# Eight gathers in the middle of a DeepFM-like kernel: waiting on each other's landing in place of a gram round

## The chip, the cores and the metric

The kernel runs on one core of one Trainium2 chip. The metric is the device time of one execution in microseconds. A core has TensorE (matmuls; PE in the profile), VectorE (DVE), ScalarE (ACT), GpSimd (POOL) and SyncE (SP), each with its own queue of instructions in a fixed order, and 16 DMA engines that all queues share. Engines wait for each other by semaphores.

## The reference

A batch of 512 samples, each with 13 dense features and 26 indices. Field i's index picks a row of 64 numbers from table i. The 26 rows, all 325 products of two different rows (the upper triangle of a gram matrix) and the dense features form a vector of 2002, which goes through one dense layer with ReLU and a second one with a single output:

```
sparse_embed = emb_tables[field_idx[None, :], x_sparse]      # 512 x 26 x 64
z = sparse_embed.reshape(B, N_FIELDS * K)                    # 1664 numbers
gram = jnp.einsum('bik,bjk->bij', sparse_embed, sparse_embed)
inner = gram[:, iu, ju]                                      # 325 numbers, i < j
dnn_in = jnp.concatenate([x_dense, z, inner], axis=-1)       # 2002 numbers
h = jax.nn.relu(dnn_in @ w1 + b1)                            # w1: 2002 x 2002
out = jax.nn.sigmoid(h @ w2 + b2)
```

## The kernel before

**Tiling.** The batch is cut into four tiles `bt` of 128 samples. The 1664 gathered numbers are 13 tiles of 128 rows, in seven groups `g`: groups 0 to 5 hold four fields (two tiles), group 6 the last two fields (one tile). Three more tiles (13 to 15) hold the gram products, the dense features and the bias. The 2002 columns of w1 are two halves, each of two chunks of about 500 columns. One "product" is one row tile, one half of the columns and one batch tile: six matmuls, since every float32 is split into a rounded part and a rest (`x_hi`, `x_lo`, `w_hi`, `w_lo`) and three of the four cross terms are kept (line 1062). There are 136 products. Batch tiles 0 and 1 are done first (phase A, both halves), then 2 and 3 (B1 and B2, one half each).

**Gathers.** GpSimd's queue gathers embedding rows by indirect DMAs of 128 rows (line 819), 104 in all, in the order `ARRIVALS`: 28 arrivals, each one batch tile's rows of one group (four gathers, or two for group 6). Arrivals 0 to 13 belong to batch tiles 0 and 1, arrivals 14 and 15 are group 6 of tiles 2 and 3, arrivals 16 and 17 are group 0 of tiles 2 and 3, arrival 18 group 1 of tile 2, and so on; arrival 27 is the last. They land in a ring of `ER` = 5 buffers `E`, so arrival k waits until arrival k-5 has been transposed (`turned`). After each gather but the first four, GpSimd fills a small tile `pace` and waits for that fill (line 827); the loads of weight pieces 4 to 7 count these fills. Before arrival `PAUSE` = 16 GpSimd waits until `RESUME` = 4 gram rounds are done (line 817).

**From arrival to product.** VectorE transposes an arrival (`T`, line 942; group 6 by line 938 and a copy into `X24`), ScalarE rounds it (`x_hi`, line 869), VectorE takes the rest (`x_lo`, line 955), and TensorE may use it. ScalarE and VectorE also copy it, rearranged, into `ET` (lines 874 and 960), from which TensorE makes the grams: rounds 0 to 3 for batch tiles 0 and 1, rounds 4 to 7 for tiles 2 and 3 (line 1035). The grams are copied to `G` (lines 887 and 973), stored and fetched again in another order by SyncE's queue (`gram_dram`, `x_in`, lines 788 to 800), split like the rest (lines 861 and 955) and used by the products of tiles 13 to 15. Each gram round of tiles 2 and 3 needs the copying-out of the round before.

**Weights.** 64 pieces of half a megabyte are loaded by SyncE's queue into a ring of 5 (line 774); a load waits until the piece five places earlier has been split. ScalarE rounds a piece (`w_hi`, line 843), VectorE takes the rest (`w_lo`, line 925), into rings of 7.

**Order.** A planner in the same file (`make_orders`) walks through the work with estimated durations and writes out the order of each engine's queue: at each step TensorE takes, among the next six steps of a list, the first whose inputs the planner holds ready; ScalarE and VectorE take what is wanted soonest. `gather()` is its picture of GpSimd's queue. On the chip each engine then keeps to its written order.

Of the kernel before, what the change touches and what calls it, by code (L numbers as in the profile page):

```python
# [60 lines left out]
ER = 5  # L61
# [8 lines left out]
PATIENCE = 0.5  # L70
ET_REST = 0.13
LOOK = 0.5
PAUSE, RESUME = 16, 4
SOON = 4
GROUPS = P // 4
PER_BANK = 8
# [137 lines left out]
def make_orders():  # L214
# [32 lines left out]
    pool_at, queue_at = 3.6, 0.0  # L247
# [5 lines left out]
    e_landed, g_issued = [], []  # L253
# [11 lines left out]
    def gather():  # L265

        nonlocal pool_at
        while len(e_landed) < len(ARRIVALS):
            k = len(e_landed)
            if k >= ER:  # L270
                if ("turn", k - ER) not in done:
                    return
                pool_at = max(pool_at, done["turn", k - ER] + HOP)
            if k == PAUSE:
                if ("gram", RESUME - 1) not in done:
                    return
                pool_at = max(pool_at, done["gram", RESUME - 1] + HOP)
            for _ in range(GROUP_GATHERS[ARRIVALS[k][1]]):
                pool_at += 1.25 if k < 2 else 1.50
                g_issued.append(pool_at)  # L280
            e_landed.append(pool_at + (1.3 if k < 2 else 1.9))

# [23 lines left out]
    def update():  # L306

        nonlocal next_hi
        gather()
        while len(w_landed) < len(pieces):  # L310
            m = len(w_landed)
# [180 lines left out]
    while left or ready["act"] or ready["dve"]:  # L492
        engine = min(clock, key=lambda e: clock[e])
        others = min(clock[e] for e in clock if e != engine)
        if engine == "pe":
# [11 lines left out]
            _, at, best = min(soon)  # L507
# [19 lines left out]
        if near:  # L527
            at = min(ready[engine][op] for op in near)
# [79 lines left out]
def build(nc, dense_t, idx, base, emb, w1, w2, b2, out, gram_dram):  # L608
    with ExitStack() as ctx:
# [3 lines left out]
        def sem(name):  # L613
            return ctx.enter_context(nc.semaphore(name))
# [38 lines left out]
        paced = sem("paced")  # L653
# [3 lines left out]
        e_landed = [sem(f"e_landed{n}") for n in range(ER)]  # L657
# [149 lines left out]
        @block.gpsimd  # L807
        def _(pool):
            nc.gpsimd.memset(ones[:], 1.0).then_inc(ones_ready, 1)
            nc.gpsimd.memset(ET[:, :, :, FIELDS:Q, :], 0.0).then_inc(et_pad_ready, 1)  # L810
            pool.wait_ge(idx_ready, 1)
            at = 0
            for k, (bt, g) in enumerate(ARRIVALS):
                if k >= ER:
                    pool.wait_ge(turned, k - ER + 1)
                if k == PAUSE:
                    pool.wait_ge(gram_done, RESUME)
                for j in range(GROUP_GATHERS[g]):
                    nc.gpsimd.indirect_dma_start(  # L819
                        out=E[:, k % ER, j, :], out_offset=None, in_=emb_rows,  # L820
                        in_offset=bass.IndirectOffsetOnAxis(ap=row_idx[:, at:at + 1], axis=0))\
                      .then_inc(e_landed[k % ER], 16)
                    at += 1
                    if at == SOON:
                        pool.wait_ge(idx_ready, 2)
                    if at > SOON:
                        nc.gpsimd.memset(pace[:], 0.0).then_inc(paced, 1)  # L827
                        pool.wait_ge(paced, at - SOON)

        @block.scalar  # L830
        def _(act):
# [306 lines left out]
```

## Time and profile before

| | us |
|---|---|
| median of 3 runs | 216.36 |
| lowest and highest run | 214.12, 219.39 |
| the profiled execution's own time | 217.16 |
| its span, from the first to the last instruction | 214.8 |
| TensorE busy | 201.6 |
| VectorE busy | 146.8 |
| ScalarE busy | 129.8 |
| GpSimd busy | 126.7 |

All durations come from the one profiled execution. Its span is shorter than its time by 2.36 us, which lie around the first and last instruction. Matmuls are pipelined, so a matmul's duration (0.39 us) is longer than the step from one to the next (about 0.23 us). GpSimd's time for a gather is the time in which it writes the transfer's descriptors; the rows land later.

### The profile page before, as it was taken

To read this page: it belongs to the slowest core of one execution; us is meant where nothing else is said; L and a number is where in the kernel's file an instruction comes from. 1 tells how busy PE (TensorE), PEld (TensorE's weight loads), DVE (VectorE), ACT (ScalarE), POOL (GpSimd) and SP (SyncE) were. 2 spreads that over 40 slices of the span, in tenths; PEclk is the share of its full clock that TensorE was granted. 3 is DMA by queue.
4 is the path that set the end of the run, shared out by engine and by line. 5 is a ranking of instruction groups with operands and counts; after the bars stand their busy time and mean duration, and the time that the engine had idled before them with its cause. 6 is when DMAs were issued, how large, how long until landed. Compare 5 with 4: busy or idle time off the path is not lost.

```text
span 214.8 us, 3900 instructions
## 1 busy us (share of the span) xinstructions
PE 201.6 (94%) x1340; PEld 161.7 (75%) x1340; DVE 146.8 (68%) x345; ACT 129.8 (60%) x258; POOL 126.7 (59%) x210
## 2 busy tenths in 40 slices
PE   8789987999898999999999699999989999999994
PEld 8647865887686888877888588787768878787882
DVE  3577519288844868769479796877588488673473
ACT  2676235288937958978257745988697478442201
POOL 5778778788787877008788778887888300000000
PEclk9999997999999999999999999999999999999999
DMA  5686899968484832336887486789785727123100
GB/s 156 179 273 170 252 359 323 322 185 301 128 258 105 263 136 24 103 61 164 274 273 224 136 253 160 215 283 309 231 301 157 238 51 227 39 35 62 32 0 0
DMA packets 15388, 39.00 MB, mean 182 GB/s; under 512 B 3881, under 2 KB 5281, under 8 KB 15369
## 3 DMA queue, kind: packets, MB, share of 16 engines
q1 hardware_dynamic: 11688, 35.27, 51.5%
q0 software_dynamic: 3328, 3.41, 7.3%
q8 instruction: 10, 0.16, 0.3%
q10 hardware_dynamic: 353, 0.08, 0.2%
q14 instruction: 9, 0.07, 0.1%
HBM read 37.71 MB, written 0.69 MB: 179 GB/s over the span
## 4 chain that ended last, share of the span: by engine, by line
PE 43%; POOL 35%; issue 9%; DMA 6%; DVE 4%; ACT 1%; POOLq 0%; DVEq 0%; ACTq 0%
PE slot L1062 39%; POOL E L819 30%; DMA E<-emb,row_idx 6%; POOL pace L827 5%; PE slot L1035 4%; DVE G L973 1%; ACT w_hi L843 1%; DMA x_idx<-idx 1%; DVE x_lo L955 1%; DVE slot L999 1%; DVE T L942 0%; ACT x_hi L869 0%; DVE parked L964 0%; DVE w_lo L925 0%; ACT result L898 0%
## 5 line engine op out<-in xcount | busy, mean ns | idle before, releaser
L819 POOL DMA_INDIRECT E<-emb,row_idx x104 | 108.9, 1047 | 41.0 <-POOL pace L827 26.5
L1062 PE MATMUL slot<-w_hi,x_hi 128*128 128x500 f32 (+6 forms) x256 | 103.2, 403 | 8.4 <-DVE x_lo L955 7.8
L1062 PE MATMUL slot<-w_lo,x_hi 128*128 128x500 f32 (+6 forms) x256 | 100.3, 392 | 0.0
L1062 PE MATMUL slot<-w_hi,x_lo 128*128 128x500 f32 (+6 forms) x256 | 100.2, 391 | 0.0
L925 DVE TENSOR_TENSOR w_lo<-w_raw,w_hi 128x500 fp32r<-128x500 f32 (+6 forms) x128 | 80.0, 670 | 17.4 <-ACT w_hi L843 17.1
L843 ACT CAST w_hi<-w_raw 128x1000 fp32r<-128x1000 f32 (+6 forms) x64 | 65.3, 1029 | 28.9 <-DMA w_raw<-w 15.3
L1062 PEld LDWEIGHTS slot<-w_hi,x_hi 128*128 128x128 f32 (+3 forms) x256 | 48.6, 190 | 23.8 <-DVE x_lo L955 12.8
L1062 PEld LDWEIGHTS slot<-w_hi,x_lo 128*128 128x128 f32 (+3 forms) x256 | 48.6, 190 | 10.0
L1062 PEld LDWEIGHTS slot<-w_lo,x_hi 128*128 128x128 f32 (+3 forms) x256 | 48.8, 191 | 9.3 <-issue 0.2
L874 ACT COPY ET<-T 32x128 f32<-32x128 f32 (+4 forms) x90 | 32.5, 361 | 2.1
L942 DVE STREAM_TRANSPOSE T<-E 128x256 f32<-128x256 f32 x24 | 10.6, 442 | 18.4 <-DMA E<-emb,row_idx 18.3
L869 ACT CAST x_hi<-T 128x256 fp32r<-128x256 f32 x24 | 9.7, 406 | 19.1 <-DVE T L942 19.0
L827 POOL MEMSET pace<- 128x64 f32 x100 | 16.7, 167 | 0.1
L973 DVE COPY G<-slot 26x208 f32<-26x208 f32 x31 | 11.5, 370 | 5.4 <-PE slot L1035 4.4
L960 DVE COPY ET<-T 32x128 f32<-32x128 f32 (+3 forms) x54 | 14.0, 259 | 1.6
L887 ACT COPY G<-slot 26x208 f32<-26x208 f32 x33 | 10.7, 324 | 5.7 <-PE slot L1035 4.8
L955 DVE TENSOR_TENSOR x_lo<-T,x_hi 128x256 fp32r<-128x256 f32 x24 | 10.1, 422 | 3.9 <-ACT x_hi L869 3.8
L999 DVE SCALAR_TENSOR_TENSOR slot<-slot,w_all 128x500 f32<-128x500 f32 (+1 forms) x16 | 10.7, 690 | 2.3 <-PE slot L1062 2.1
L1035 PEld LDWEIGHTS slot<-ET 64*64 64x64 f32 x512 | 8.5, 135 | 3.4 <-issue 2.1
L1035 PE MATMUL slot<-ET 64*64 64x52 f32 x512 | 9.5, 221 | 0.5 <-DVE G L973 0.5
L955 DVE TENSOR_TENSOR x_lo<-x_in,x_hi 117x128 fp32r<-117x128 f32 (+2 forms) x12 | 3.4, 288 | 8.2 <-ACT x_hi L861 8.2
L861 ACT CAST x_hi<-x_in 117x128 fp32r<-117x128 f32 (+2 forms) x12 | 3.4, 297 | 9.2 <-DMA x_in<-G 4.6
(33 smaller groups left out, 47.5 us busy)
## 6 DMA issues: line engine op xcount, KB each, us to landing
w_raw<-w SPq DMA_DIRECT2D x32, 501.0 KB, 4.9
w_raw<-w SPq DMA_DIRECT2D x32, 500.0 KB, 4.6
E<-emb,row_idx POOLq DMA_INDIRECT x104, 4.1
w_all<-w SPq DMA_DIRECT2D x1, 1001.0 KB, 8.4
gram_dram<-G SPq DMA_DIRECT2D x8, 84.5 KB
x_in<-gram_dram SPq DMA_DIRECT2D x8, 42.0 KB
x_in<-G SPq DMA_DIRECT2D x4, 58.5 KB
x_in<-G SPq DMA_DIRECT2D x4, 19.5 KB
```

What stands on the lines that cost most here:

```text
L819: nc.gpsimd.indirect_dma_start(out=E[:, k % ER, j, :], out_offset=None, in_=emb_rows, in_offset=bass.IndirectOffsetOnAxis(ap=row_idx[:, at ...
L827: nc.gpsimd.memset(pace[:], 0.0).then_inc(paced, 1)
L843: nc.scalar.copy(w_parts(m)[0], w_source(m)).then_inc(w_hi_ready, 1)
L874: nc.scalar.copy(*et_copy(bt, part, i, h, half)).then_inc(et_by_act, 1)
L887: nc.scalar.copy(gram_place(bt % 2, s, rnd), gram_view(bt, s, b)).then_inc(g_copied_act, 1)
L925: nc.vector.tensor_tensor(lo[:, cols], w_source(m)[:, cols], hi[:, cols].bitcast(F32), ALU.subtract)\
L955: nc.vector.tensor_tensor(lo, src, hi.bitcast(F32), ALU.subtract).then_inc(x_split, 1)
L960: nc.vector.tensor_copy(*et_copy(bt, part, i, h, half)).then_inc(et_by_dve, 1)
L973: nc.vector.tensor_copy(gram_place(bt % 2, s, rnd), gram_view(bt, s, b)).then_inc(g_copied_dve, 1)
L999: nc.vector.scalar_tensor_tensor(out=acc, in0=acc, scalar=0.0, in1=w2_all[:, at:at + width], op0=ALU.max, op1=ALU.mult, accum_out=parts[:, ...
L1035: last = nc.tensor.matmul(slot[AUX[bt]][64 * c:64 * c + 64, at:at + 2 * FIELDS], e.rearrange("k s f -> k (s f)"), e[:, :, 0:FIELDS], start ...
L1062: last = nc.tensor.matmul(slot[s][:, q * BANK:q * BANK + CHUNKS[h][q][1]], x, w[:, cols], start=(first and m == 0), stop=(end and m == 2))
```

## The change

Arrivals 16 and 17 no longer wait for the fourth gram round. Each of their eight gathers waits until the gather before it has landed: the first of an arrival for the preceding arrival's landing, the others for their own arrival's gathers so far. They are not followed by a pace fill; the fills are counted apart (`fills`), and what counts them elsewhere is unchanged. The wait for the fourth gram round stands before arrival 18. The planner is given 2.60 us for each of the eight gathers in place of 1.50, and the pause at 18; so the orders that it writes for all engines may differ too.

```diff
-PAUSE, RESUME = 16, 4
+SLOW = (16, 18)
+PAUSE, RESUME = 18, 4
@@ gather(), in the planner
-                pool_at += 1.25 if k < 2 else 1.50
+                pool_at += 1.25 if k < 2 else 2.60 if k in range(*SLOW) else 1.50
@@ GpSimd's queue
-            at = 0
+            at, fills = 0, 0
+            landed = [0] * ER
             for k, (bt, g) in enumerate(ARRIVALS):
                 if k >= ER:
                     pool.wait_ge(turned, k - ER + 1)
                 if k == PAUSE:
                     pool.wait_ge(gram_done, RESUME)
                 for j in range(GROUP_GATHERS[g]):
+                    if k in range(*SLOW):
+
+                        before = k if j else k - 1
+                        pool.wait_ge(e_landed[before % ER], landed[before % ER])
+                    landed[k % ER] += 16
                     nc.gpsimd.indirect_dma_start(
...
-                    if at > SOON:
+                    if at > SOON and k not in range(*SLOW):
+                        fills += 1
                         nc.gpsimd.memset(pace[:], 0.0).then_inc(paced, 1)
-                        pool.wait_ge(paced, at - SOON)
+                        pool.wait_ge(paced, fills)
```

## Rows read from the trace of the kernel before

**Rows 1.** The page's first part: busy time, share of the span, instructions.
```profile
PE 201.6 (94%) x1340; PEld 161.7 (75%) x1340; DVE 146.8 (68%) x345; ACT 129.8 (60%) x258; POOL 126.7 (59%) x210
```

**Rows 2.** The chain that ended last: start us, us, what.
```profile
96.73 0.95 POOL E L819
...
166.77 4.67 DMA E<-emb,row_idx
...
172.86 2.98 PE slot L1062 x12
...
179.88 1.11 PE slot L1035 x64
...
183.92 1.16 PE slot L1035 x64
...
188.00 22.90 PE slot L1062 x99
```

**Rows 3.** TensorE's timeline from 115: start, us, what, [idle before <- releaser].
```profile
120.07 0.50 PE L1062 MATMUL slot<-w_hi,x_hi 128*128 128x500 f32 x1 [1.62 <-DVE x_lo L955]
...
160.05 0.50 PE L1062 MATMUL slot<-w_hi,x_hi 128*128 128x500 f32 x1 [1.01 <-DVE x_lo L955]
...
172.86 0.49 PE L1062 MATMUL slot<-w_hi,x_hi 128*128 128x500 f32 x1 [0.23 <-DVE x_lo L955]
...
186.82 1.18 PE L1035 MATMUL slot<-ET 64*64 64x52 f32 x64 [0.24 <-DVE G L973]
```

**Rows 4.** GpSimd's timeline around the pause, the same columns.
```profile
84.11 0.95 POOL L819 DMA_INDIRECT E<-emb,row_idx  x1 [0.27 <-POOL pace L827]
...
96.73 0.95 POOL L819 DMA_INDIRECT E<-emb,row_idx  x1 [11.51 <-PE slot L1035]
...
108.40 0.95 POOL L819 DMA_INDIRECT E<-emb,row_idx  x1 [0.27 <-POOL pace L827]
```

**Rows 5.** Gathers, issue to landing; stretches 75-86, 113-120, 140-150 in this order.
```profile
DMA to landing us min/median/max: 2.7/2.8/2.8
...
DMA to landing us min/median/max: 2.5/3.8/4.4
...
DMA to landing us min/median/max: 4.6/4.9/5.2
```

**Rows 6.** Stretches: us, busy time of each engine (instructions), granted clock, DMA share, GB/s.
```profile
30.00:40.00 10.00, 7.75 (x28) 5.99 (x27) 6.81 (x13) 3.60 (x5) 8.10 (x15) 0.83 0.96 316
...
80.00:86.00 6.00, 6.00 (x134) 4.94 (x126) 5.05 (x15) 4.87 (x14) 4.40 (x8) 1.00 0.27 29
...
91.00:97.00 6.00, 5.74 (x143) 4.54 (x142) 4.03 (x10) 4.62 (x11) 0.27 (x1) 1.00 0.36 65
97.00:103.00 6.00, 5.76 (x26) 4.38 (x25) 5.94 (x14) 4.30 (x9) 4.92 (x9) 1.00 0.59 146
103.00:109.00 6.00, 6.00 (x29) 4.97 (x28) 2.76 (x8) 2.94 (x7) 4.91 (x9) 1.00 0.94 321
...
120.00:130.00 10.00, 9.93 (x44) 8.26 (x45) 9.93 (x24) 5.25 (x10) 8.22 (x14) 1.00 0.60 176
```

**Rows 7.** VectorE's timeline: the transposes of arrivals 13, 16 and 17.
```profile
85.14 0.45 DVE L942 STREAM_TRANSPOSE T<-E 128x256 f32<-128x256 f32 x1
...
105.75 0.45 DVE L942 STREAM_TRANSPOSE T<-E 128x256 f32<-128x256 f32 x1 [1.59 <-DMA E<-emb,row_idx]
...
112.76 0.45 DVE L942 STREAM_TRANSPOSE T<-E 128x256 f32<-128x256 f32 x1 [0.94 <-DMA E<-emb,row_idx]
```

**Rows 8.** ScalarE's timeline near the end.
```profile
199.70 0.30 ACT L861 CAST x_hi<-x_in 123x128 fp32r<-123x128 f32 x1 [2.44 <-DMA x_in<-gram_dram]
```

**Rows 9.** TensorE's timeline early in the run, the columns of rows 3.
```profile
33.71 0.49 PE L1062 MATMUL slot<-w_hi,x_hi 128*128 128x500 f32 x1 [2.25 <-DVE x_lo L955]
...
34.49 0.39 PE L1062 MATMUL slot<-w_hi,x_hi 128*128 128x500 f32 x1
...
35.41 0.62 PE L1062 MATMUL slot<-w_hi,x_hi 128*128 128x500 f32 x1
```

## The prediction

> **What bounds the kernel now.** The page's first part comes first: TensorE is busy for 201.6 of 214.8 us [rows 1]. So there is little to win: whatever a gather does, it can only take away time in which TensorE waits. The chain that ended last, in order of time, says who makes it wait. It runs through the fourth gram round, then at 96.73 steps over to GpSimd, stays with its gathers until the last one (issued at 166.77, landed 4.67 us later), goes through VectorE's transpose and split, and returns to TensorE at 172.86. From there TensorE sets the end [rows 2]. The reader is to see that from 96.7 to 171.4 the gathers are one unbroken row: whatever moves the first gather of arrival 18 moves arrival 27 as well.
>
> How hard does TensorE lean on that row? Its timeline with idle times answers. After the pause it waits four times for more than a trifle: 1.62 us at 120.07, 1.01 at 160.05, 0.23 at 172.86 and 0.24 at 186.82 [rows 3], 3.1 us in all. The waits at 160.05 and 172.86 end with the split of an x that has just arrived. If the late arrivals come a time d later, TensorE comes d later at 172.86, since nothing but 0.23 us of waiting stands in between. If they come earlier, the end gains at most the 2.86 us of the first three waits.
>
> **The change, part by part.** *Removed:* the hold of arrivals 16 and 17 until the fourth gram round. GpSimd stood idle 11.51 us there [rows 4]. Also removed for their eight gathers: the pace fill after each one; only the loads of weight pieces 4 to 7 count fills, early in the run, so nothing waits for these.
>
> *Added:* each of the eight gathers waits for the landing of the one before. GpSimd's queue holds only gathers and fills, so what stands behind a waiting gather is arrival 18 and all that follow. Arrival 18's new wait for the fourth gram round costs nothing as long as the slow gathers end after 96.73, the time at which that wait ends today [rows 2]; they do, as the sum shows. Arrivals 16 to 18 take the buffers of arrivals 11 to 13, transposed in that order; the last of these begins at 85.14 [rows 7], so no buffer is waited for. No DMA is added; eight gathers of 128 rows start at other times.
>
> *Price of a slow gather.* Before, gathers follow one another every 1.39 us, landing unseen. Now a period is the time from issue to landing plus the step to the next issue, 0.27 us behind the pace fill [rows 4]. From issue to landing the view of the gathers gives 2.8 us between 75 and 86, 3.8 between 113 and 120, 4.9 between 140 and 150, with 2.5 the shortest [rows 5]. The table by stretches says which applies: the DMA engines are 27% busy from 80 to 86 and 36% from 91 to 97, then 59% to 103 and 94% to 109 [rows 6]. So the first half of the eight runs in quiet, the second under weight loads.
>
> The sum: the last gather of arrival 15 is issued at 84.11 [rows 4] and lands 2.8 later, at 86.9. Arrival 16 is issued at 87.2, 90.2, 93.3 and 96.4 (3.07 apart). For the loaded half I take 3.3 us, midway between the 2.8 of quiet and the 3.8, because the gathers measured at 3.8 stood in a queue behind each other, which a lone one does not. That gives 3.57 a period: arrival 17 is issued at 99.9, 103.5, 107.1 and 110.7. Its last issue ends 0.95 later [rows 4], and arrival 18 begins 0.27 behind it, at 111.9. Today it begins at 108.40 [rows 4]: d = +3.5 us. Eight gathers one by one take longer than the pause and eight fast ones. Arrival 16 lands at about 100, some 5.7 us earlier than today (its transpose starts at 105.75), while arrival 17 lands near 114, about 1.2 later than today's 112.76 [rows 7].
>
> Bounds of d: with 2.5 us for all, arrival 18 begins at 107.5, d = -0.9. With 2.8 for the first half and 4.9 for the second it begins at 118.3, d = +9.9.
>
> The Trainium skill, in DMA: Bandwidth & Descriptors, section "Anatomy of one DMA — SWDGE (gpsimd) path", puts a transfer at a fixed 2.0 us or so plus its bytes over 436 GB/s; for the 32 KB of a gather that is an estimate of 2.1 us. By it arrival 18 would begin at about 104, and the sum would turn to a gain. No row of gathers here is that short.
>
> *What of d is caught.* The planner that writes every engine's order is told that a slow gather takes 2.60 us, so it will lay out new orders. TensorE may pick among the next six steps. At 172.86 two products of another piece, whose x and weights are there, could go ahead of the wait; a product of six matmuls takes 1.39 us (22.90 us for 99 of them [rows 2]), so 2.8 us. But these two stand today between gram rounds and cover the copying-out of each; the last round, with one product before it, starts 2.90 us after the round ahead (183.92 to 186.82), against 4.04 with two (179.88 to 183.92) [rows 2, 3]; a round of 1.16 and a product of 1.39 leave 0.35 of that as waiting. Moved away, the two leave two more such waits. So at most 2.1 us is caught, at least nothing. Behind the grams nothing catches more: ScalarE already waits 2.44 us for the stored and fetched gram at 199.70, right before its products [rows 8], so late grams pass to the end. I take 1.5 caught, nearer the upper end, since the planner does know of the delay.
>
> Net: +3.5 - 1.5 = +2.0 us. Against the profiled execution's own 217.16 us (span 214.8 and 2.36 around it) that is 219.2; that execution stands 0.8 above the median, so on the median of 216.36 it is 218.4 us, 0.9% slower. The three runs shown span 214.1 to 219.4, so about 2% is what can be told from no change.
>
> **Rivals.** *A, the gathers land fast.* Alone in the queue, each lands in 2.5 us or less even under load. For it: 2.5 occurs between 113 and 120 [rows 5]. Against: the 94% of the DMA engines in 103 to 109 [rows 6]. Then arrival 18 begins 0.9 or more earlier, and with it the waits at 172.86 and 160.05 shrink; from d = -2.9 on, the gain ends, for TensorE then has no wait left there. Middle: -1.9 us, 214.5. The rule of the Trainium skill on the fixed cost, from the page and section named above, would put d at about -4, beyond the end of this gain.
>
> *B, a wait long enough to cost clock (slower by over 2%).* At 33.71 TensorE waited 2.25 us for one split; soon after, matmuls took 0.62 in place of 0.39 us [rows 9], and the stretch 30 to 40 has a mean granted clock of 0.83 [rows 6], a spell at the lower of the two levels, 1.2 GHz. The missing 0.17 of ten us is a price of 1.7 us. After the 1.62 at 120.07 no such spell followed (120 to 130 has 1.00 [rows 6]). If the planner's orders catch nothing of d, the wait on arrival 27 becomes 3.5 + 0.23 in one piece, above 2.25: +3.5 + 1.7 = +5.2, 221.6. It decides as soon as one wait reaches about 2.25 us, at 172.86 or at arrival 17, where VectorE's queue stops at a transpose whose gather is late (it did for 0.94 us at 112.76 [rows 7]) and holds the weight splits behind it. Against it: the delay is spread over ten arrivals, and a planner that expects it splits it up.
>
> *C, the hold was free.* Arrival 18 begins within 1 us of 108.4, since eight periods happen to fill the old pause; TensorE's waits stay, 216.4. This is the case between A and the forecast, with periods of some 3.0 us throughout.
>
> **How the numbers follow.** Forecast (+0.5 to +4.3 us) 0.47, C 0.18, A 0.17, B and a d beyond 5.8 (5.8 - 1.5 = 4.3) together 0.18. Faster by over 2% means more than 4.3 us, above the 2.86 at stake; only the spread of runs brings it: 0.04. Slower by over 2%: B with the long d, 0.18. Within: 0.78. The range goes from 214.0 (A a little below its middle) to 222.5 (B); beyond it lie the far end of d, up to +9.9, and the spread of runs below, together 0.2.
>
> **What would show it.** Eight gathers without fills from about 87, 3.1 us apart, then 3.5 or more; if all are under 2.9 apart, A. Arrival 18's first gather near 112 (under 108.4: the sum has failed in its landing time). TensorE's waits between 115 and 175: 5 to 6 us in pieces, none of 2.25 or more; a granted clock below 1.00 there is B. Two products more ahead of the fifth gram round show that the planner caught some. If arrival 18 begins late and the end does not move, more than 2.1 us was caught, and the weak step is that one.

## The result and the profile after

The changed kernel takes 227.83 us (median of ten runs) against 216.45 for the kernel before; the ratio is 1.049, with a 95% interval of 1.043 to 1.055. The forecast of 218.4 us and its range up to 222.5 were too low. The profiled execution has a span of 224.7 us, 9.9 more than before. Here and below a ratio compares only the executions within 1.5% of the fastest of their kernel, so it need not be the quotient of the medians.

GpSimd's timeline of the changed kernel around the eight slow gathers (start, us, what, idle before and who ended it; line 826 is the gather) answers to [rows 4]:

```profile
83.59 0.95 POOL L826 DMA_INDIRECT E<-emb,row_idx  x1 [0.27 <-POOL pace L835]
...
87.88 0.95 POOL L826 DMA_INDIRECT E<-emb,row_idx  x1 [3.18 <-DMA E<-emb,row_idx]
91.59 0.94 POOL L826 DMA_INDIRECT E<-emb,row_idx  x1 [2.75 <-DMA E<-emb,row_idx]
94.38 0.94 POOL L826 DMA_INDIRECT E<-emb,row_idx  x1 [1.85 <-DMA E<-emb,row_idx]
98.84 1.68 POOL L826 DMA_INDIRECT E<-emb,row_idx  x1 [3.52 <-DMA E<-emb,row_idx]
104.42 1.09 POOL L826 DMA_INDIRECT E<-emb,row_idx  x1 [3.91 <-DVE T L950]
108.26 1.12 POOL L826 DMA_INDIRECT E<-emb,row_idx  x1 [2.75 <-DMA E<-emb,row_idx]
111.97 0.94 POOL L826 DMA_INDIRECT E<-emb,row_idx  x1 [2.59 <-DMA E<-emb,row_idx]
116.83 0.94 POOL L826 DMA_INDIRECT E<-emb,row_idx  x1 [3.90 <-DMA E<-emb,row_idx]
118.07 0.94 POOL L826 DMA_INDIRECT E<-emb,row_idx  x1 [0.31 <-issue]
```

The eight take from 87.88 to 118.07, where arrival 18 begins; before, it began at 108.40 [rows 4]. So the row of gathers is, in the forecast's term for this delay, d = 9.67 us late, and the span grew by 9.9. (The row at 104.42 names VectorE's transpose, but the buffer that arrival 17 takes had been transposed long before; what it waited for is the landing of arrival 16, which the chain below puts at 98.84 + 4.82 = 103.66.)

The view of the gathers of the changed kernel, between 87 and 118, in the form of [rows 5]:

```profile
DMA to landing us min/median/max: 2.4/3.5/4.8
```

The chain of the changed kernel that ended last (start, us, what), as [rows 2]:

```profile
83.59 3.51 DMA E<-emb,row_idx
87.16 0.72 issue
87.88 3.44 DMA E<-emb,row_idx
91.33 0.26 issue
91.59 2.53 DMA E<-emb,row_idx
94.12 0.26 issue
94.38 4.20 DMA E<-emb,row_idx
98.58 0.26 issue
98.84 4.82 DMA E<-emb,row_idx
...
152.08 5.79 DMA E<-emb,row_idx
...
159.29 27.57 PE slot L1070 x120
...
197.96 22.90 PE slot L1070 x99
```

The landings of the slow gathers are now links of the chain. It leaves the gathers at arrival 23 (issued at 152.08) and TensorE waits on no arrival after 159.29.

TensorE's timeline of the changed kernel, its waits, and one matmul behind the longest, against [rows 3] and [rows 9]:

```profile
122.42 0.79 PE L1070 MATMUL slot<-w_hi,x_hi 128*128 128x500 f32 x1 [5.87 <-DVE x_lo L963]
...
123.42 0.62 PE L1070 MATMUL slot<-w_hi,x_lo 128*128 128x500 f32 x1
...
133.88 0.79 PE L1070 MATMUL slot<-w_hi,x_hi 128*128 128x500 f32 x1 [2.26 <-DVE x_lo L963]
...
159.29 0.49 PE L1070 MATMUL slot<-w_hi,x_hi 128*128 128x500 f32 x1 [1.78 <-DVE x_lo L963]
...
189.76 1.18 PE L1043 MATMUL slot<-ET 64*64 64x52 f32 x64 [1.79 <-DVE G L981]
...
196.78 1.18 PE L1043 MATMUL slot<-ET 64*64 64x52 f32 x64 [0.24 <-DVE G L981]
```

Where 3.1 us were waited before there are 11.9 now. The table by stretches of the changed kernel, as [rows 6], shows the DMA engines' load under the slow gathers and the clock behind the two long waits:

```profile
91.00:97.00 6.00, 5.72 (x86) 4.28 (x82) 5.18 (x13) 5.36 (x14) 1.89 (x2) 1.00 0.41 116
97.00:103.00 6.00, 5.81 (x25) 4.75 (x26) 4.15 (x9) 2.44 (x5) 1.68 (x1) 1.00 0.57 152
103.00:109.00 6.00, 6.00 (x28) 5.01 (x27) 4.97 (x13) 4.04 (x9) 1.83 (x2) 1.00 0.94 356
...
115.00:121.00 6.00, 1.56 (x7) 0.95 (x5) 1.71 (x5) 1.18 (x4) 3.33 (x6) 0.94 0.13 41
121.00:127.00 6.00, 4.58 (x11) 3.73 (x12) 3.29 (x9) 3.58 (x9) 4.91 (x9) 0.50 0.12 27
...
133.00:139.00 6.00, 5.12 (x16) 4.19 (x17) 5.93 (x14) 2.38 (x4) 4.91 (x10) 0.72 0.41 107
```

The 5.87 us wait has a story of its own in VectorE's queue. Its timeline in the changed kernel, as [rows 7]:

```profile
103.69 0.45 DVE L950 STREAM_TRANSPOSE T<-E 128x256 f32<-128x256 f32 x1 [2.53 <-DMA E<-emb,row_idx]
...
119.27 0.45 DVE L950 STREAM_TRANSPOSE T<-E 128x256 f32<-128x256 f32 x1 [7.22 <-DMA E<-emb,row_idx]
...
121.01 0.39 DVE L957 COPY X<-T 64x64 f32<-64x64 f32 x2
...
122.08 0.29 DVE L963 TENSOR_TENSOR x_lo<-X,x_hi 128x128 fp32r<-128x128 f32 x1 [0.22 <-ACT x_hi L877]
```

VectorE stood 7.22 us at arrival 17's transpose. Behind it in the queue was the copy of arrival 15 (line 957), whose gathers had landed by 87.1; TensorE's wait ended with the split of that old arrival at 122.08. So two explanations were open. **Theory Q:** the row on GpSimd's queue sets the end, and whatever moves arrival 18's first gather moves the end by as much. **Theory O:** the orders are the trouble: they were written for gathers of 2.60 us, and VectorE's queue blocks on an arrival that comes later than that. Two smaller rivals were tried with them: **N**, that gathers beside the gram rounds' stores and fetches cost something whatever their pace, and **W**, that waiting for landings hurts in a way of its own.

### The profile page after: what moved, and what is told of

Read it like the earlier page. It is cut to its first block, busy times and chain, and to the rows that moved or that the text cites. A ratio compares the mean times of both kernels' runs of the same rounds, so it can differ in the third digit from the quotient of the medians.

```text
span 224.7 us, 3892 instructions
## 1 busy us (share of the span) xinstructions
PE 203.3 (90%) x1340; PEld 163.8 (73%) x1340; DVE 146.9 (65%) x343; ACT 130.7 (58%) x260; POOL 124.6 (55%) x202
## 4 chain that ended last, share of the span: by engine, by line
POOL 42%; PE 26%; DMA 15%; issue 13%; DVE 3%; POOLq 0%; ACT 0%; DVEq 0%
POOL E L826 37%; PE slot L1070 24%; DMA E<-emb,row_idx 14%; POOL pace L835 6%; PE slot L1043 2%; DVE G L981 1%; DMA x_idx<-idx 1%; DVE slot L1007 1%; DVE T L950 0%; DVE w_lo L933 0%; DVE x_lo L963 0%; ACT result L906 0%; POOLq L817 0%; DVE wrap L913 0%; DVE wrap L916 0%
## 5 line engine op out<-in xcount | busy, mean ns | idle before, releaser
L1070 PEld LDWEIGHTS slot<-w_hi,x_hi 128*128 128x128 f32 (+3 forms) x256 | 49.1, 192 | 29.7 <-DVE x_lo L963 17.5
L1070 PEld LDWEIGHTS slot<-w_hi,x_lo 128*128 128x128 f32 (+3 forms) x256 | 49.3, 192 | 10.3
L1070 PEld LDWEIGHTS slot<-w_lo,x_hi 128*128 128x128 f32 (+3 forms) x256 | 49.4, 193 | 9.5 <-issue 0.2
L950 DVE STREAM_TRANSPOSE T<-E 128x256 f32<-128x256 f32 x24 | 10.6, 442 | 27.6 <-DMA E<-emb,row_idx 27.5
L835 POOL MEMSET pace<- 128x64 f32 x92 | 15.3, 166 | 0.1
L968 DVE COPY ET<-T 32x128 f32<-32x128 f32 (+4 forms) x53 | 13.8, 260 | 1.6
L895 ACT COPY G<-slot 26x208 f32<-26x208 f32 x33 | 10.7, 324 | 5.4 <-PE slot L1043 4.7
L1015 PE MATMUL slot<-ones 128*128 128x128 f32 x50 | 7.4, 320 | 1.0 <-POOL ones L810 1.0
```

Of the source, the lines that this page charges most:

```text
L895: nc.scalar.copy(gram_place(bt % 2, s, rnd), gram_view(bt, s, b)).then_inc(g_copied_act, 1)
L950: nc.vector.transpose(to, src).then_inc(turned, 1)
L968: nc.vector.tensor_copy(*et_copy(bt, part, i, h, half)).then_inc(et_by_dve, 1)
L1070: last = nc.tensor.matmul(slot[s][:, q * BANK:q * BANK + CHUNKS[h][q][1]], x, w[:, cols], start=(first and m == 0), stop=(end and m == 2))
```

## The experiments

Ratios are against the kernel before on the same chip, with 95% intervals; arrival 18's first gather is read from GpSimd's timeline of each run.

**Queue and orders apart.** Three runs: the planner told the truth about the slow gathers; the changed queue with the orders of before; the queue of before with the changed orders.

The first, against the changed kernel:

```diff
-                pool_at += 1.25 if k < 2 else 2.60 if k in range(*SLOW) else 1.50
+                pool_at += 1.25 if k < 2 else 3.80 if k in range(*SLOW) else 1.50
```

> Only the planner's figure for a slow gather is changed, 3.80 in place of 2.60 us, about what the changed kernel's trace shows (eight in 30.2 us); GpSimd's queue is as in the change. Theory Q (the row of gathers on GpSimd sets the end): arrival 18 still begins near 118, so the time stays at 225 to 229 us; of the 11 us at most 2 come back. Theory O (orders written for gathers that are too early: VectorE's queue stops 7.22 us at arrival 17's transpose with arrival 15's copy behind it): the 5.87 us wait of TensorE and the clock spell behind it go, and the time comes down to 219 us or less.

The second, against the changed kernel and in the planner only:

```diff
-            if k == PAUSE:
+            if k == 16:
-                pool_at += 1.25 if k < 2 else 2.60 if k in range(*SLOW) else 1.50
+                pool_at += 1.25 if k < 2 else 1.50
```

> GpSimd's queue as in the change, the planner as in the kernel before (1.50 us, pause before arrival 16), so every other engine keeps the orders of before. Theory Q: 225 to 229 us, since arrival 18 begins near 118 whatever the orders are. Theory O: these orders expect arrival 17 earlier still, so the wait gets longer: 229 us or more.

The third, against the changed kernel and in GpSimd's queue only:

```diff
...
-                if k == PAUSE:
+                if k == 16:
...
-                    if k in range(*SLOW):
-                        before = k if j else k - 1
-                        pool.wait_ge(e_landed[before % ER], landed[before % ER])
...
-                    if at > SOON and k not in range(*SLOW):
+                    if at > SOON:
```

> GpSimd's queue as before (pause before arrival 16, fills after each gather), the planner as in the change, so the other engines keep the changed orders. Theory Q: arrival 18 begins near 108.4 and the time is 215 to 218 us. Theory O: the orders themselves are worse, 219 us or more.

| run | arrival 18 begins | median, us | ratio |
|---|---|---|---|
| the change | 118.07 | 227.83 | 1.049 (1.043 to 1.055) |
| e1: told 3.80 | 122.41 | 228.35 | 1.052 (1.042 to 1.062) |
| e2: changed queue, orders of before | 118.89 | 226.37 | 1.038 (1.024 to 1.053) |
| e3: queue of before, changed orders | 108.52 | 216.28 | 0.996 (0.991 to 1.001) |

The queue alone carries the loss (the interval of e2 takes in the 1.049 of the change), the orders alone none of it that can be measured. In e2 VectorE stood even longer at the same place, as its timeline shows:

```profile
120.12 0.45 DVE L950 STREAM_TRANSPOSE T<-E 128x256 f32<-128x256 f32 x1 [9.34 <-DMA E<-emb,row_idx]
```

and the time is no worse. Theory O expected 229 us or more there and 219 or less in e1; both fail. The blocked queue decides where TensorE waits, not how long in all: a wait that it is spared at 122 it would meet later, on the same late row. In e1's trace arrival 18 is 14.0 us late and the span (226.0) is 11.2 longer, so 2.8 us are caught; against the change itself, 4.3 us more of lateness bring 1.3 us more of span. That the planner's knowledge caught them is not shown, since e6 below catches as much with the figure of 2.60.

**The same lateness without a landing wait.** Each slow gather is followed by fourteen fills and waits for no landing; against the changed kernel:

```diff
...
-                    if k in range(*SLOW):
-                        before = k if j else k - 1
-                        pool.wait_ge(e_landed[before % ER], landed[before % ER])
...
-                    if at > SOON and k not in range(*SLOW):
+                    for _ in range(0 if at <= SOON else 14 if k in range(*SLOW) else 1):
```

> The changed kernel's lateness without a wait for any landing: each gather of arrivals 16 and 17 is followed by fourteen fills, some 4.1 us apart, so arrival 18 begins near 118 again; the planner is told 2.60 as in the change. Theory Q (only the time at which arrival 18 begins counts): 225 to 229 us. Rival W (the waits for landings hurt in a way of their own): clearly below, under 223 us.

The median is 228.28 us, ratio 1.058 (1.050 to 1.066). GpSimd's timeline of that run:

```profile
119.04 0.95 POOL L820 DMA_INDIRECT E<-emb,row_idx  x1 [0.60 <-POOL pace L829]
```

Arrival 18 begins 10.6 us late and the time is 11.8 us longer, with no landing waited for. Theory W falls: the landing waits matter only through the time that they take.

**More of the same cost.** Arrival 18 made slow as well; against the changed kernel:

```diff
-SLOW = (16, 18)
+SLOW = (16, 19)
```

> The suspected cost made larger: arrival 18's four gathers wait for landings too, the planner is told so. At the 4.1 us apart that the changed kernel shows, arrival 19 begins near 134.5 where the changed kernel has 123.6. Theory Q: the time grows by the same 11 us, to 236 to 241 us. If the engines' orders or a reserve of other work catch a later row (rival C), it stays under 233 us.

The median is 234.49 us, ratio 1.088 (1.080 to 1.096). Arrival 19 begins at 133.72, as expected, 10.1 us later than the 123.63 of the change, but only 6.7 us arrive at the end. Both expectations miss: a reserve exists that takes a third of so long a delay (in e1 it took a fifth), more than the 2.1 us of the forecast. Which steps make it up was not taken apart. So theory Q holds in kind, but its "by as much" does not hold beyond the lateness of the change.

**The row moved forward.** Four fills in place of a landing wait, with the changed orders (e4), with the orders of before (e7) and with the planner told the pace (e8); then a wait only at the first gather of each arrival (e5, and again with more rounds as e5b).

e4 is the run with fourteen fills (e11) with four in their place; e7 has its queue of GpSimd and the planner of the kernel before; e8 has the same queue and one figure changed:

```diff
-                    for _ in range(0 if at <= SOON else 14 if k in range(*SLOW) else 1):
+                    for _ in range(0 if at <= SOON else 4 if k in range(*SLOW) else 1):
```

```diff
-                pool_at += 1.25 if k < 2 else 2.60 if k in range(*SLOW) else 1.50
+                pool_at += 1.25 if k < 2 else 2.00 if k in range(*SLOW) else 1.50
```

e5 and e5b, against the changed kernel:

```diff
-                    if k in range(*SLOW):
-
-                        before = k if j else k - 1
-                        pool.wait_ge(e_landed[before % ER], landed[before % ER])
+                    if k in range(*SLOW) and j == 0:
+                        pool.wait_ge(e_landed[(k - 1) % ER], landed[(k - 1) % ER])
```

> Arrivals 16 and 17 are not held, but in place of waiting for a landing each of their gathers is followed by four fills of 0.44 us, so they go out about 2.7 us apart, close to the planner's 2.60. Arrival 18 should begin near 107, 1.3 us earlier than in the kernel before. Theory Q: the time is 213.5 to 216.5 us. Theory O: the orders now fit as well, so the same. If gathers beside the gram rounds' stores cost something of their own (a theory N), it stays above 218 us.

> GpSimd's queue of the run paced by time (arrival 18 begins near 104, 4.4 us earlier than before), all other engines with the orders of before. Theory Q with its cap: the waits at 120, 160 and 173, 2.86 us in all, shrink or go, 213.5 to 215.5 us. Rival R (TensorE has other bounds right behind the gathers, so earlier arrivals are worth nothing): 216 us or more.

> The same queue, and the planner told the 2.00 us that its trace shows in place of 2.60. If the 1.79 us wait between two gram rounds, which every run with the changed orders shows, comes from the planner's belief in late arrivals, it goes, and the time is 213.5 to 215.5 us (theory Q with its cap). Rival R: 216 us or more.

> As the change, but only the first gather of arrivals 16 and 17 waits for a landing (that of the arrival before); the other three of each follow at once. Two landings are waited for in place of eight, so arrival 18 should begin near 102 in place of 118. Theory Q (the end follows arrival 18's first gather, and earlier than about 105 there is nothing more to win): 214 to 217 us. Rival N (what costs is that these gathers run beside the gram rounds' stores and fetches at all): above 220 us.

> The run with one wait per arrival again, with more rounds, since its four times lay between 215.7 and 220.9 us. Its trace has arrival 18 at 102.5, 5.9 us earlier than before. Theory Q: 214 to 217 us. If the changed orders (a wait of 1.79 us between two gram rounds) or spells of a lower clock are part of every run, 218 to 221 us.

A fill behind a fill turned out to cost 0.21 us and not 0.44, so e4's gathers went out 2.0 us apart.

| run | arrival 18 begins | median, us | ratio |
|---|---|---|---|
| e4 | 103.98 | 216.08 | 1.002 (0.998 to 1.007) |
| e7 | 103.78 | 213.96 | 0.989 (0.985 to 0.993) |
| e8 | 103.94 | 214.14 | 0.991 (0.986 to 0.995) |
| e5 | 102.50 | 219.96 | none; four runs from 215.7 to 220.9 |
| e5b | 102.80 | 216.15 | 0.995 (0.991 to 0.999) |

An earlier row is worth about 1%, and here the orders do count. e4 starts its late arrivals 4.4 us earlier than before and gains nothing measurable; its TensorE waits at the gram rounds as every run with the orders for 2.60 us does, while e7 does not. TensorE's timeline of e4, then of e7, at the rounds:

```profile
178.63 1.18 PE L1037 MATMUL slot<-ET 64*64 64x52 f32 x64 [1.79 <-DVE G L975]
...
185.65 1.18 PE L1037 MATMUL slot<-ET 64*64 64x52 f32 x64 [0.24 <-DVE G L975]
```

```profile
182.92 1.18 PE L1037 MATMUL slot<-ET 64*64 64x52 f32 x64 [0.24 <-DVE G L975]
```

In the orders made for late arrivals the two products that covered the copying-out of a gram round stand elsewhere, and 1.79 us come in their place: that is the price of the planner's caution, and it is gone in e8, where one figure of the planner differs. The forecast had two products moved ahead of the rounds, at 0.35 us for each; they were moved, but both from between the same two rounds, so that nothing was left there to cover the copying-out. e5's median lies between its two expectations, and its four runs tell no more; e5b, with two landing waits in place of eight, is as fast as the kernel before or a little faster.

**No hold at all.** The kernel before without the wait for the gram rounds, in the planner too (e9) or only in the queue (e10, the second part of this edit alone); against the kernel before:

```diff
-            if k == PAUSE:
-                if ("gram", RESUME - 1) not in done:
-                    return
-                pool_at = max(pool_at, done["gram", RESUME - 1] + HOP)
...
-                if k == PAUSE:
-                    pool.wait_ge(gram_done, RESUME)
```

> The kernel before with the hold at arrival 16 taken out of GpSimd's queue and of the planner: the gathers go on 1.39 us apart through the gram rounds, arrival 18 begins near 97, 11 us earlier than before. Theory Q with its cap: 213.5 to 215.5 us, no better than the run paced at 2.0 us, since TensorE has at most 2.86 us to win. Rival N (gathers beside the gram rounds' stores and fetches delay these): 217 us or more, with longer waits of TensorE at the gram products near 97 to 110.

> The same queue of GpSimd, all other engines with the orders of before. Theory Q with its cap: 213.5 to 215.5 us. Rival N: 217 us or more.

e9 takes 213.36 us, ratio 0.985 (0.979 to 0.991), the lowest median of all; e10 215.73, ratio 0.997 (0.993 to 1.002). Both lie just outside the 213.5 to 215.5 us of theory Q, e9 below and e10 above. The profiled execution of e10, its shortest at 213.61, spans 211.3 us as that of e9 does with 211.4; why its median lies higher was not taken apart. GpSimd's and TensorE's timelines of e9:

```profile
96.55 1.19 POOL L813 DMA_INDIRECT E<-emb,row_idx  x1 [0.27 <-POOL pace L821]
```

```profile
93.33 1.18 PE L1029 MATMUL slot<-ET 64*64 64x52 f32 x64 [0.76 <-DVE G L967]
97.76 0.49 PE L1056 MATMUL slot<-w_hi,x_hi 123*128 123x502 f32 x1 [0.31 <-DVE x_lo L949]
118.75 0.50 PE L1056 MATMUL slot<-w_hi,x_hi 128*128 128x500 f32 x1 [1.65 <-DVE x_lo L949]
...
183.23 1.18 PE L1029 MATMUL slot<-ET 64*64 64x52 f32 x64 [0.24 <-DVE G L967]
```

The two waits on late arrivals at 160.05 and 172.86 [rows 3] are gone, together 1.24 us. Rival N falls as well: with gathers running through the gram rounds, TensorE waits 0.76 us at the fourth round and 0.31 at the first gram product behind it, not the several microseconds of N.

## Why the prediction was wrong

- **The price of a slow gather, the step that failed.** The forecast had the first at 87.2, it went out at 87.88; the other seven were put 3.36 us apart on the mean (87.2 to 110.7) and were 4.14 apart (87.88 to 116.83). Seven times 0.78 and the 0.7 at the start make 6.2, which is the whole way from d = 3.5 to 9.67. The half taken as quiet was the first mistake: three periods of 3.65 (87.88 to 98.84) in place of 3.07. A landing of 2.8 us had been read between 75 and 86; the last of arrival 15 already took 3.51, and the four of arrival 16 are 3.44, 2.53, 4.20 and 4.82 in the chain, with DMA shares of 41 and 57% from 91 to 103 against the 27% of 80 to 86 [rows 6]. The loaded half was 4.50 a period (98.84 to 116.83) in place of 3.57: lone gathers, too, come close to the 4.9 of [rows 5], and taking 3.3 because a lone one does not stand in a queue was the weak argument. While each of the eight was under way the trace has the DMA engines 5 and 15% busy for the two shortest (2.40 and 2.53 us) and 40% or more for the other six (3.44 to 4.82); but the one under the fullest load took only 3.58, so the share alone does not set the time. That a lone gather stands behind the weight loads is argued from these shares; no run took the loads away.
- **The step from landing to next issue** was 0.26 inside an arrival, as taken, but 0.72 at the head of arrival 16 and 0.76 at that of 17 (103.66 to 104.42).
- **The upper bound held:** +9.9 for d, 9.67 measured. That is luck in part, as two errors cancel: its quiet half has 3.07 us a period where 3.65 came, its loaded half 5.17 where 4.50 came. The range left it out as unlikely.
- **One for one** fits on the late side: d = 9.67 and span +9.9; 10.6 and +10.5 in e11 (span 225.3). That it fits so closely is luck in part. In the profiled execution of the kernel before, TensorE's clock fell early, behind the wait of 2.25 us at 33.71 [rows 6] [rows 9], and the fourth gram round, which ends the hold [rows 4], came 1.9 us later than in the changed kernel. The granted clock in 40 slices of the span (a tenth of full speed to the digit, 9 for 0.9 and more) and TensorE's timeline at that round, before:

```profile
PEclk9999997999999999999999999999999999999999
```

```profile
94.73 1.18 PE L1035 MATMUL slot<-ET 64*64 64x52 f32 x64 [0.26 <-DVE G L973]
```

And in the changed kernel:

```profile
PEclk9999999999999999999997697999999999999999
```

```profile
92.83 1.18 PE L1043 MATMUL slot<-ET 64*64 64x52 f32 x64 [0.24 <-DVE G L981]
```

Without that delay arrival 18 of the kernel before would begin near 106.5 and d would be some 11.6, an estimate from these rows. The ratio of the times is 10.7 us of 216.45, and 9.4 to 12.0 by its interval. So the 1.5 us that were to be caught do not show in the two spans; by this estimate about 1 us was caught, as two products moved ahead (2.8 us) at the price of 1.79 would give, and the interval takes in nothing and 1.5 alike. The same 1.9 us lies in every lateness that is counted from 108.40.
- **The cap on a gain** was about right in size but not in its parts: a row that begins 11.9 us earlier (e9) brought 3.2 us of the median, where 2.86 had been worked out as the most. Of the three waits in the 2.86, the first still stands in e9 (1.65 us at 118.75), and only the other two, 1.24 us, are gone. Of the 3.4 us between the profiled spans 2.2 are TensorE's busy time (199.4 on the page of e9, after 201.6 [rows 1]), as the early spell of low clock is missing there.
- **Rival B** came in its form but not in its sum. The waits of 5.87 and 2.26 us were each followed by a granted clock of 0.50 and 0.72 over their stretch, and no spell followed the 1.78 at 159.29. TensorE's busy time rose by 1.7 us (203.3 on the page, after 201.6 [rows 1]). Yet in this execution the spells cost the end nothing: behind both of them TensorE still waited 1.78 us at 159.29, and the chain up to there is GpSimd's row, so without them it would have waited longer for the same arrival. This is read from the chain; a run with the lateness and without the spells was not tried. The length of a wait alone, the forecast's 2.25 us, does not tell whether the clock falls: in e5 a wait of 1.80 us at 51.69 was followed by a granted clock of 0.57 (52 to 56), in e2 one of 2.19 us at 33.40 by 1.00 (34 to 40).
- **The rule of the Trainium skill** (DMA: Bandwidth & Descriptors, section "Anatomy of one DMA — SWDGE (gpsimd) path"), by which such a transfer is estimated at 2.1 us, gives less than any of the eight took here: the shortest took 2.4, with the DMA engines 5% busy meanwhile, the longest 4.8.

## What to carry to other kernels

A wait for a landing turns a hidden latency into the period of the queue; cost it with the landings seen under the traffic that it will run beside (here 3.4 to 4.8 us with the DMA engines 40% busy or more), and multiply by the number of waits in a row before comparing it with the pause that it replaces. Where one queue feeds the rest of a kernel, read its lateness at the first item after the change: that one number told here which runs were slower, whatever the other engines' orders were, though not by how much (e1 and e6). And a plan that expects lateness has a price of its own when the row comes early (ratio 1.002 in e4, 0.989 in e7 and 0.991 in e8); in e3, with the row of before, it had none that can be measured.

## What the runs showed of the hardware that had not been expected

A gather of 32 KB with no other gather before it took 2.4 to 4.8 us from issue to landing within 30 us of one run (the changed kernel). GpSimd's next gather followed a landing by 0.26 us inside an arrival and by 0.72 and 0.76 at the heads of arrivals 16 and 17, where two waits stand in the queue; that the second wait makes the difference was not tried. Four fills in a row took 0.80 us on GpSimd (e4), though a single one with its wait had seemed to cost 0.44.
